# Degree-count one-hots laid out with the chunk innermost, in a one-core graph layer

### What does this kernel compute?

```python
deg  = segment_sum(ones, dst, N) + 1          # a self loop more for every node
dinv = rsqrt(maximum(deg, 1e-12))
xw   = x @ Wg
gcn  = segment_sum(xw[src] * (dinv[src] * dinv[dst])[:, None], dst, N) + bg
```

### Which lines change?

The count of chunks per tile goes from 17 to 18, in halves of 10 and 8. The one-hots lie with the chunk innermost (before: the class innermost). The counter is no longer one row of 128 read with a broadcast, but is written once, repeated for each of 10 chunks, at the end of `nodes`, where the results of the last two tiles go later; so ScalarE's copies of these two wait for the last bins.

```diff
-    HIST = -(-CHUNKS // TILES)
+    HIST = -(-CHUNKS // TILES) + 1
...
-        HALF = (-(-HIST // 2), HIST // 2)
+        HALF = (10, HIST - 10)
         mod_hot = [... .bitcast(BF16)
-                   .rearrange("p (c j) -> p c j", j=P) for h in range(2)]
+                   .rearrange("p (j c) -> p j c", c=HALF[0]) for h in range(2)]
+        counter = nodes[:, TILES * D - HALF[0] * 64:].bitcast(BF16).rearrange("p (j c) -> p j c", c=HALF[0])
...
-            pool.iota(iota_bf[:, :], pattern=[[1, P]], base=0, channel_multiplier=0,
+            pool.iota(counter, pattern=[[1, P], [0, HALF[0]]], base=0, channel_multiplier=0,
...
                 g_keep(i * 2, 0, P)
+                if i == FULL // 2 - 1:
+                    g_step(FULL, 0, P)
+                    act.wait_ge(s["bins_used"], done(2 * FULL + 1))
                 g_keep(i * 2 + 1, 1, P)
-            g_step(FULL, 0, P)
             g_keep(FULL, 0, P)
...
-                dve.tensor_tensor(mod_hot[half][:, 0:count, :],
-                                  iota_bf[:, :].unsqueeze(1).to_broadcast([P, count, P]),
-                                  cols(dst_mod).unsqueeze(2).to_broadcast([P, count, P]), ALU.is_equal)\
+                dve.tensor_tensor(mod_hot[half][:, :, 0:count], counter[:, :, 0:count],
+                                  cols(dst_mod).unsqueeze(1).to_broadcast([P, P, count]), ALU.is_equal)\
                     .then_inc(s["bins_ready"], 1)
...
-                    last = pe.matmul(banks[5][:, 0:TILES], mod_hot[half][:, c, :], div_hot[half][:, c, 0:TILES],
+                    last = pe.matmul(banks[5][:, 0:TILES], mod_hot[half][:, :, c], div_hot[half][:, 0:TILES, c],
                                      start=False, stop=False, skip_group_check=True)
```

More of the change, by code:

```diff
@@ L146, in build_layer @@
         dst_div = own_rows[:, :].bitcast(BF16)[:, 0:COLS]
-        HALF = (-(-HIST // 2), HIST // 2)
+        HALF = (10, HIST - 10)
         mod_hot = [stage[:, 2:6, :].rearrange("p a d -> p (a d)")[:, h * HALF[0] * 64:(h + 1) * HALF[0] * 64]
-                   .bitcast(BF16).rearrange("p (c j) -> p c j", j=P) for h in range(2)]
+                   .bitcast(BF16).rearrange("p (j c) -> p j c", c=HALF[0]) for h in range(2)]
         DIVW = TILES + 1
+        counter = nodes[:, TILES * D - HALF[0] * 64:].bitcast(BF16).rearrange("p (j c) -> p j c", c=HALF[0])
         div_base = 2 * HALF[0] * 64
@@ L154, in build_layer @@
                    [:, div_base + h * HALF[0] * DIVW // 2:div_base + (h + 1) * HALF[0] * DIVW // 2]
-                   .bitcast(BF16).rearrange("p (c j) -> p c j", j=DIVW) for h in range(2)]
-        iota_bf = sb("iota_bf", [P, P], BF16)
+                   .bitcast(BF16).rearrange("p (j c) -> p j c", c=HALF[0]) for h in range(2)]
         zero_bf = sb("zero_bf", [P, P], BF16)
@@ L747, in bins @@
                 dve.wait_ge(s["bins_used"], freed(t * 2 + half, 2))
-                dve.tensor_tensor(div_hot[half][:, 0:count, 0:TILES],
-                                  iota_bf[:, 0:TILES].unsqueeze(1).to_broadcast([P, count, TILES]),
-                                  cols(dst_div).unsqueeze(2).to_broadcast([P, count, TILES]), ALU.is_equal)
-                dve.tensor_tensor(mod_hot[half][:, 0:count, :],
-                                  iota_bf[:, :].unsqueeze(1).to_broadcast([P, count, P]),
-                                  cols(dst_mod).unsqueeze(2).to_broadcast([P, count, P]), ALU.is_equal)\
+                dve.tensor_tensor(div_hot[half][:, 0:TILES, 0:count], counter[:, 0:TILES, 0:count],
+                                  cols(dst_div).unsqueeze(1).to_broadcast([P, TILES, count]), ALU.is_equal)
+                dve.tensor_tensor(mod_hot[half][:, :, 0:count], counter[:, :, 0:count],
+                                  cols(dst_mod).unsqueeze(1).to_broadcast([P, P, count]), ALU.is_equal)\
                     .then_inc(s["bins_ready"], 1)
```

### Where does the old version spend its time?

How to read it: one execution, slowest core, us unless ns; L and a number is a source line. 1 busy time by engine, 2 the same in 40 slices (tenths; PEclk the granted TensorE clock), 3 DMA queues, 4 the chain that set the end, 5 groups by cost and what they waited for, 6 DMA issues and landing times.

```text
span 2014.7 us, 28085 instructions
## 1 busy us (share of the span) xinstructions
PE 1724.5 (86%) x8385; PEld 1369.6 (68%) x8385; DVE 1644.1 (82%) x3589; ACT 881.0 (44%) x1593; POOL 1044.2 (52%) x1105
## 2 busy tenths in 40 slices
PE   3888853999999998799999889988898998998896
PEld 2666642777777776578777767766676776776775
DVE  6888883888778878678777778888799888998997
ACT  1222212555555555455555556655333333433342
POOL 0000004776777777577878758887344444444440
PEclk9999977999999999789999989999888988988997
DMA  3445468888888887677777768877566555565652
GB/s 137 157 159 169 165 224 271 280 281 278 270 267 279 283 284 243 196 230 242 243 240 230 231 184 247 265 240 239 150 200 191 177 173 174 184 190 172 197 178 82
DMA packets 179599, 433.20 MB, mean 215 GB/s; under 512 B 24558, under 2 KB 26218, under 8 KB 179432
## 3 DMA queue, kind: packets, MB, share of 16 engines
q0 software_dynamic: 71120, 233.10, 39.3%
q1 hardware_dynamic: 87180, 159.65, 23.4%
q10 hardware_dynamic: 21132, 38.50, 5.1%
HBM read 354.13 MB, written 77.03 MB: 214 GB/s over the span
## 4 chain that ended last, share of the span: by engine, by line
PE 44%; DVE 37%; issue 6%; ACT 5%; DMA 4%; POOL 1%; SPq 1%; DVEq 1%; ACTq 0%; POOLq 0%; another core or an unknown queue 0%
PE bank L1066 9%; PE bank L1065 9%; PE bank L1064 9%; PE bank L1143 8%; PE bank L1145 7%; DVE stage L751 6%; DVE split L798 4%; DVE rows L798 3%; DVE bn_parts L986 3%; DVE stage L748 2%; ACT split L502 2%; DVE one_hot L794 2%; DMA split<-scaled_g,index_slots 2%; DVE stage L1007 2%; DVE stage L1008 2%
## 5 line engine op out<-in xcount | busy, mean ns | idle before, releaser
L435 POOL DMA_INDIRECT split<-scaled_g,index_slots x490 | 531.3, 1084 | 386.0 <-PE bank L1145 253.2
L435 POOL DMA_INDIRECT rows<-scaled_g,index_slots x392 | 429.2, 1095 | 206.6 <-PE bank L1145 98.8
L1143 PE MATMUL bank<-split,one_hot 128*128 128x512 f32 x882 | 390.5, 443 | 146.9 <-DVE split L798 79.4
L502 ACT CAST split<-split 128x512 fp32r<-128x512 f32 x490 | 301.6, 620 | 430.2 <-PE bank L1145 264.9
L798 DVE TENSOR_TENSOR split<-split 128x512 fp32r<-128x512 f32 x490 | 339.1, 692 | 71.9 <-ACT split L502 41.7
L502 ACT CAST split<-rows 128x512 fp32r<-128x512 f32 x392 | 241.6, 620 | 300.4 <-PE bank L1145 200.1
L794 DVE TENSOR_SCALAR one_hot<-node_id,dst_slots 128x128 fp32r<-128x128 f32 x882 | 254.7, 289 | 103.3 <-PE bank L1145 69.6
L1064 PE MATMUL bank<-weights,operands 128*128 128x512 f32 x784 | 328.3, 419 | 3.7 <-issue 3.7
L1143 PEld LDWEIGHTS bank<-split,one_hot 128*128 128x128 f32 x882 | 171.1, 194 | 233.5 <-DVE rows L798 83.2
L1066 PE MATMUL bank<-weights,operands 128*128 128x512 f32 x784 | 320.5, 409 | 0.0
L1065 PE MATMUL bank<-weights,operands 128*128 128x512 f32 x784 | 320.2, 408 | 0.0
(11 more groups left out here) (195 smaller groups left out, 2845.5 us busy)
## 6 DMA issues: line engine op xcount, KB each, us to landing
turned_x<-operands SPq DMA_DIRECT2D x49, 512.0 KB, 3.3
operands<-turned_x SPq DMA_DIRECT2D x49, 512.0 KB
stage<-values SPq DMA_DIRECT2D x98, 256.0 KB
stage<-in_x SPq DMA_DIRECT2D x96, 256.0 KB, 3.5
scaled_g<-nodes SPq DMA_DIRECT2D x49, 256.0 KB, 3.3
own_rows<-scaled_g SPq DMA_DIRECT2D x49, 256.0 KB
values<-stage ACTq DMA_DIRECT2D x49, 256.0 KB
combine<-values SPq DMA_DIRECT2D x49, 256.0 KB
```

Source lines behind the costliest of these rows:

```text
L435: pool.indirect_dma_start(out=plain(row_ring[k % RING]), out_offset=None, in_=table, in_offset=bass.IndirectOffsetOnAxis(ap=index_slots[:, ...
L502: act.copy(hi_ring[k % SPLIT], plain(row_ring[k % RING])).then_inc(s["chunk_rounded"], 1)
L1143: pe.matmul(gcn_banks[seq % 2][:, :], one_hot[:, slot, :], hi_ring[slot], start=k == 0, stop=False, skip_group_check=True)
```

### How fast was the old version?

| | |
|---|---|
| median of 3 runs | 2010.58 us |
| the profiled execution, its span | 2016.58 us, 2014.7 us |
| TensorE, VectorE, ScalarE, GpSimd busy | 86%, 82%, 44%, 52% of the span |
| first stage (x @ Wg and degree count) | 42 to 282 us |
| of 200 to 250 us: TensorE, VectorE, ScalarE busy | 42.6, 42.2, 11.2 us |
| granted TensorE clock there, share of full | 1.00 |
| L748, 441 and 392 elements per partition | 615 and 567 ns each |
| VectorE idle before L761, for ScalarE's copy (L479) | 37.5 us in 24 waits |

### What was expected?

The first stage was taken as bound by a ring of TensorE and VectorE, a pair taking 9.67 us. Minus 16 us from pairs of 9.0 us and plus 1 us at the end made minus 15 us: 1996 us, range 1984 to 2042.

### Faster or slower?

Slower: a run takes 1.8% more time than it did.

The changed kernel takes 2047.28 us (median of 9 runs, 2037.34 to 2051.54), the kernel before 2010.81 us (10 runs beside them). The ratio is 1.0181, 95% interval 1.0161 to 1.0202: slower by about 36 us. The profiled execution took 2054.03 us, with a span of 2052.0 us.

A forecast was written before the change was run, and what follows sets the result against it.

The forecast's parts named there:

- two elements per cycle: VectorE's comparisons in the first stage: 1280 elements in some 0.75 us, a tile's four comparisons in 1.95 us instead of 3.75.
- the rival without this gain (2022 us): First stage: comparisons do not speed up, the extra chunk adds about 0.45 us a pair, 2022 us; no chance given.
- wait only for the turned tile: First stage: comparisons end within the product, so TensorE waits only for the turned tile; turns and wait 2.04 us a pair.
- I estimate 35 ns a bin: TensorE's bins with operands 20 bytes apart: 0.63 us a tile, 9.0 us a pair, minus 16 us.
- the prediction's own sum: TensorE's pair of tiles, 18 bins as quick as before: 2.87 + 0.47 + 2.87 + 0.47 + 2.04 = 8.7 us.
- The rival that had the stepped reads run at half rate: TensorE's bins at 52 ns each, a pair 9.65 us, time 2011 us, unchanged; chance 2 in 10.
- The prediction's way to a slower time: Stationary operand loses its quick load: a bin 100 ns, 18 bins 1.8 us, a pair 11.4 us, time 2053 us.
- The extra 1 us at the end of the stage: End of first stage: two copies of 0.59 us stand behind the last bins instead of one beside them, plus 1 us.

### Why was the prediction wrong?

The cause of the outcome: with ten chunks innermost, TensorE reads both one-hots of a bin (one chunk's weight load and matmul) 20 bytes apart, and a bin takes about 93 ns instead of 25 ns. Per pair of tiles this puts 3.38 us of bins where bins and their waits had taken 1.90 us, so that a pair takes 11.13 us instead of 9.67 us; over 24.5 pairs that is 36 us. The medians differ by 36 us too (ratio 1.0181), but that the two agree so closely is partly luck, as the end of this section shows. With the same VectorE work and TensorE's reads packed (adjacent elements), the kernel took 1981.69 us, and with two chunks innermost, a step of 4 bytes, 1983.6 us, both faster than the kernel before.

Point by point:

- That VectorE would do two elements per cycle with adjacent bf16 operands was right in kind: 1280 elements took 819 ns against the 0.75 us that was expected, and a tile's four comparisons 2.27 us against 1.95 us (3.75 us before). So the rival without this gain (2022 us) fell. The Trainium skill's page "VectorE: DVE Perf Modes", section "What auto-detection actually checks", names 16-bit tensors with a step of one as the condition for this mode; the trace agrees, with 0.64 ns an element against 1.17 ns with broadcasts innermost.
- That TensorE would then wait only for the turned tile was right: the waits for one-hots (47 of them, 12.1 us) vanished, and with packed reads a pair took 8.70 us, as the sum had it for bins of 26 ns.
- The step that failed is the price of TensorE's stepped reads: "I estimate 35 ns a bin". No row priced a read with a step, and the estimate was set near the packed price of 26 ns. It was 93 ns. Put into the prediction's own sum, 93 ns gives a pair of 2.87 + 1.67 + 2.87 + 1.67 + 2.04 = 11.12 us, and 11.13 us was measured. At 18 bins a tile and 49 tiles, the missing 58 ns are 51 us, as much as lies between 1996 and 2047 us.
- The rival that had the stepped reads run at half rate (52 ns a bin, time unchanged) fell as well. The Trainium skill's page "SBUF — State Buffer", section "Door 1: The DMA port swizzle", has each access that crosses to a new line of 16 bytes pay a penalty, and has consecutive accesses to one line run at full bandwidth from two hits on a line. The first part agrees with the runs (85 ns a bin with every element of the moving operand on a new line); the second does not for TensorE's moving operand, where two elements on a line (a step of 4) took 45 ns a bin against 25 ns packed, and the measurement decides.
- The prediction's way to a slower time had the size (100 ns a bin, a pair of 11.4 us, 2053 us) but half the mechanism, so its size was in part luck. It blamed the stationary load. With the stationary one-hots alone 20 bytes apart, a bin took 64 ns and the kernel 2014.94 us; with the moving ones alone, 86 ns and 2049.9 us. The range ended at 2042 us although this case had been worked out to 2053 us and slower had a chance of 0.30: the range was cut too short at that end.
- The extra 1 us at the end of the stage was right: ScalarE's last two copies run for 1.08 us between the last bins and the load of the root's table.

One thing the medians alone would hide. In the two traces, the scaling of x @ Wg starts 43.9 us later after the change, not 37. The pairs account for 36 us and the end for 1 us, and the first pair of turns starts 0.6 us later. The rest is TensorE's clock (see the last section): in the changed kernel 5 of 23 pairs took 12.7 us instead of 11.1 us, 8 us together, while before the change all 23 took 9.7 us and only the last product ran late, by 1.6 us. The part behind the stage, which the change does not touch, was 7 us shorter in that trace (1724 against 1731 us), and only so does the total come back to about 37 us. In the traces of the six other kernels, all with the new layout or a variant of it, this part took 1712 to 1730 us, so 7 us lie within what it varies from trace to trace; whether it is chance here was not tested.

### What carries over to other kernels?

A layout that makes one engine's operands adjacent sets the step of the next engine's reads: price both before choosing. Here VectorE had its whole gain with runs of two adjacent elements, and a step of 4 bytes cost TensorE nothing; the full run of ten bought nothing more and cost 60 us (a ratio of 1.0181 against 0.9885). When no row prices the new access, leave the slow case inside the range and, if it can be tried, sweep the step first.

### What did the runs show of the hardware?

- TensorE's reads here fit a cost of about 1.75 ns for every 16-byte line that the moving operand touches: 49 bf16 elements took 25 ns at steps 1 and 2, 45 ns at 4, 65 ns at 6, 85 ns at 8, and no more at 9 and 10. The cost hides while it is below the 25 ns of a packed bin.
- The stationary load of 128 columns behaves as if it read four parts of 32 at once: 32 elements at 1.75 ns a line would be 28, 35, 42 and 56 ns at steps 4, 5, 6 and 8, and 34, 41, 49 and 64 ns were measured; 2.0 ns a line (32, 40, 48 and 64) fits better. That it has four parts is inferred from these numbers, not seen.
- The two costs overlap: at a step of 10 the stationary operand alone made 64 ns a bin, the moving one alone 86 ns, both together 93 ns.
- VectorE's faster rate holds for runs as short as two bf16 elements with a broadcast in the dimension outside them (820 ns for 1280 elements, as with runs of ten).
- With the moving operand stepped by 9 or 10 elements, TensorE did not always keep its clock. In the changed kernel, between 146 and 158 us (each row: the stretch and its length, the busy us of TensorE's matmuls, its weight loads, VectorE, ScalarE and GpSimd, then granted clock, share of the DMA engines busy, GB/s):

```profile
146.00:149.00 3.00, 3.00 (x29) 2.67 (x27) 0.00 (x0) 0.82 (x2) 0.00 (x0) 1.00 0.00 0
149.00:152.00 3.00, 2.04 (x7) 1.50 (x6) 2.61 (x6) 0.84 (x2) 0.00 (x0) 0.74 0.57 178
152.00:155.00 3.00, 3.00 (x13) 2.22 (x13) 0.61 (x2) 0.22 (x1) 0.00 (x0) 0.69 0.94 315
155.00:158.00 3.00, 3.00 (x24) 2.69 (x23) 2.02 (x4) 0.37 (x1) 0.00 (x0) 1.00 0.08 31
```

```profile
150.13 0.57 PE L1064 MATMUL bank<-split,operands 128*128 128x512 f32 x1 [0.96 <-DVE operands L761]
150.50 0.63 PE L1065 MATMUL bank<-split,operands 128*128 128x512 f32 x1
...
153.49 0.56 PE L1066 MATMUL bank<-split,operands 128*128 128x512 f32 x1
153.88 0.39 PE L1064 MATMUL bank<-split,operands 128*128 128x512 f32 x1
```

The same matmuls on the timeline: after a block of slow bins, the turns and a wait of 0.96 us, the product starts with the clock at the lower of its two levels (1.2 GHz; matmuls 0.43 us apart instead of 0.23 us) and is back at 2.4 GHz after nine matmuls, some 1.6 us late. Over the stage the granted clock averaged 0.97 in the changed kernel, and 1.00 with packed reads and with only the stationary operand stepped; with only the moving operand stepped it was 0.97 again, with 4 of 23 pairs longer by 1.6 us. In the two kernels that swept the step, with some three pairs at each, one pair each was longer by as much, at moving steps of 10 and 9, and none at moving steps up to 8 or at any stationary step. In the kernel before, one such stretch came at the end of the stage. Every pair has the same bins, turns and wait, so these alone do not explain why only some pairs lose the clock; why it falls was not tried.
